# The second layer's scan carries: 16 tiny copies move from ScalarE to GpSimd

## The chip, the cores and the metric

The kernel runs on all 8 NeuronCores of one Trainium2 chip. Each core works on one batch element of 1024 tokens with 128 features, and no core talks to another. The metric is the device time of one execution in microseconds, of the slowest core. Five engines of a core matter here: TensorE (PE), VectorE (DVE), ScalarE (ACT), GpSimd (POOL) and the DMA queue of SyncE (SP). Each runs its own instruction list in order, and they wait for each other with semaphores.

## The reference, cut to what matters

Two layers. Each has a normalised and modulated selective scan (state-space block) with a gated residual, and then a mixture of 8 experts with a gated residual. The part around the change is the scan of the second layer, over 1024 time steps, for 128 features with 16 states each:

```
dt = softplus(dt_param @ W_dt.T + b_dt) + 1e-05
A_disc = exp(-exp(A_log) * dt[..., None])
Bx = Bp[:, :, None, :] * dt[..., None] * xs[..., None]
s = A_t * s + Bx_t          # step by step over time
y = C * s.sum(-1) + D_param * xs
```

The state s at the last time step of a stretch is what the next stretch starts from. All is float32.

## The kernel before

**Tiling.** Time is cut into chunks. The second layer has five, of 128, 256, 256, 256 and 128 steps (`E1`). In each chunk the 128 x 16 feature-state rows are held as 8 blocks, each with two state groups, on 128 partitions. So there are 40 blocks q = 0 to 39, chunk q // 8. For each block four things are done.

1. GpSimd multiplies the input term, `u1_` (line 906): one instruction for both groups, 128x256 elements in the 128-step chunks and 128x512 in the others. Its results go around a ring of three buffers (`UP`), so block q waits until the scan of block q-3 is done. "Product q" is this instruction below.
2. ScalarE computes the decay, `exp1` (line 1071), two instructions of 128x256 (or 128x128), into one of four places in PSUM, in turn. The trace calls these b_rep, u and da0g (two places) after the first layer's tiles that they overlay. Block q waits for scan q-4.
3. VectorE scans, `scan1` (line 1322), two instructions per block, into the ring `sums1` of six (`SP1`). From q = 6 on, scan q waits for `s_carry1` to be at least (q-6)//2 + 1, because it overwrites a ring place whose last column must have been saved.
4. TensorE sums over the states, `sums1_` (line 1613), four blocks at a time.

**The carry copies.** Copy j (`carry1_`, j = 0 to 15) waits until the scans of blocks 2j and 2j+1 are done and copies their last columns, 128x4 elements, from `sums1` to `carry1`. The scans of the next chunk start from these, and the wait of item 3 frees the ring. So scan 6+2j is the first that needs copy j. The last chunk needs no copies, hence 16. In the trace these are the COPY instructions of line 1175.

**Around it.** SyncE spreads dt and dt times x over the partitions by DMA for each chunk (line 699). These transfers wait for `dt1` on VectorE (line 1274) and `dtx1` on GpSimd (line 890). The same engines also carry the first layer's last expert work (lines 1107, 1353, 1675), layer norms (962, 970, 985, 1242, 1249), and the second layer's routing and experts (1117, 1394, 1749, 1758).

**Order.** The order of each engine's instructions is written out by hand in `PLANNED`: each task has a place number in its engine's list, and the lists are sorted by them. Nothing is reordered at run time. An engine that waits holds all that stands behind.

Of the kernel before, what the change touches and what calls it, by code (L numbers as in the profile page):

```python
# [49 lines left out]
E1 = (128, 256, 256, 256, 128)  # L50
A0 = tuple(sum(E0[:c]) for c in range(len(E0)))
A1 = tuple(sum(E1[:c]) for c in range(len(E1)))
N0, N1 = len(E0), len(E1)
IP = SHI // 2
B0 = IP * H0
PH = KPH * IP
PC0 = H0 * KPH
NP0, NP1 = N0 * PC0, N1 * PH
VEC, GPS = range(IP)
# [6 lines left out]
SP0, SP1 = 4, 6  # L66
# [30 lines left out]
def tasks():  # L97

    order = {e: [] for e in ("sp", "pool", "act", "dve", "pe")}

    def put(engine, *names):
        for name in names:
            order[engine].append((name, ()))

    def each(engine, names, *counts):
        for name in names.split():
            for n in np.ndindex(*counts):
                order[engine].append((name, tuple(int(k) for k in n)))

    for name in ("first", "x", "conv0", "mix0", "rows", "x_rest", "mods", "low", "blk1", "moe0"):  # L110
        order["sp"].append(("load", (name,)))
    put("pool", "constants", "constants_rest", "diag_d", "fold_out0", "fold_moe0", "w_conv1", "fold_blk1")
    put("act", "silu_c", "neg_a", "low_rank")
    put("pe", "warm_up", "mods_a", "mods_b", "gate_rows", "low_rank")
    put("dve", "fills", "w_conv0", "mods_a", "mods_b", "gates")
    for pos in range(4):
        for c in range(N1 if pos == 3 else N0):
            small = (("dve", "stats aggr neg_mean"), ("act", "ln_var rstd shift")) if pos else (("dve", "stats aggr var_eps"), ("pool", "rstd shift"))
            for engine, names in small + (("act", "norm hT"), ("pe", "xnT")):
                for name in names.split():  # L120
                    order[engine].append((name, (pos, c)))
    each("pe", "xs0", N0, H0)
    each("pe", "zs0 xdbl0 dtpre0 out0", N0)
    each("act", "xs0 zs0 xdbl0 abs0", N0)
    each("dve", "dt0 ygate0 residual0 shared residual_moe0", N0)
    each("pool", "dtx0", N0)
    each("sp", "rows0 b0 c0", N0)
    each("sp", "dt_rep0 dtx_rep0", N0, H0, KPH)
    each("pe", "spread_b", N0)
    each("dve", "product", NP0)  # L130
    each("pool", "u0", NP0)
    each("act", "exp0v exp0g", NP0, 2)
    each("dve", "scan0v scan0g", NP0, 2)
    each("act", "carry0v carry0g", (N0 - 1) * PC0 // 2)
    each("pool", "hcv hcg", NP0)
    each("pe", "sums0", N0 * B0)
    each("pe", "h1 second0 combine0", N0, 5)
    each("act", "silu_h", N0, 5)
    for c in range(N0):
        for j in range(5):  # L140
            order["act" if j in BY_ACT else "dve"].append(("scale0", (c, j)))
    each("pe", "xz1 dtpre1 xdbl1 cmat out1 combT1 bias1", N1)
    each("act", "xz1 abs1 xdbl1 cmat combT1", N1)
    each("dve", "dt1 cy gate1 residual1 residual_bias1", N1)
    each("pool", "dtx1", N1)
    each("sp", "rows1 b1 store", N1)
    each("sp", "dt_rep1 dtx_rep1", N1, KPH)
    for q in range(NP1):
        order["pool"].append(("u1", (q,)))
    each("act", "exp1", NP1, 2)  # L150
    each("dve", "scan1", NP1, 2)
    each("act", "carry1", (N1 - 1) * PH // 2)
    each("pe", "sums1", NP1 // KPH)
    for c in range(N1):
        for hh in range(2):
            for i in range(E1[c] // P):
                order["pe"] += [("expert1", (c, hh, i)), ("combine", (c, hh, i))]
                order["act" if hh in BY_ACT1 else "dve"].append(("scale", (c, hh, i)))
    for f in range(2):
        for c in range(N1 if f else N0):  # L160
            order["act"] += [(f"softexp{f}", (c,)), (f"softln{f}", (c,))]
            order["pe"].append(("logits", (f, c)))
            order["act"].append(("ex", (f, c)))
            for j in range(NR1 if f else NR0):
                order["dve"].append(("route", (f, c, j)))
    return order
# [19 lines left out]
            126, 127),  # L186
    },
    "pool": {
        "constants": (0,),
        "constants_rest": (1,),  # L190
        "diag_d": (5,),
# [55 lines left out]
        "scale": (340, 384, 391, 407, 408, 426, 428, 431),  # L247
        "softexp0": (7, 45, 70, 129),
        "softln0": (8, 46, 71, 134),
# [91 lines left out]
def plan():  # L341

    order = {}
    for engine, todo in tasks().items():
        seen, at = {}, {}
        for n, (name, args) in enumerate(todo):
            k = seen.get(name, 0)
            seen[name] = k + 1
            at[name, args] = (PLANNED[engine][name][k] if PLANNED else 0, n)
        order[engine] = sorted(todo, key=lambda one: at[one])  # L350
    return order


def adaln_blocks(nc, x_in, w, out):
    order = plan()
    with ExitStack() as ctx:
        def sb(name, shape, dtype=F32):
            return ctx.enter_context(nc.sbuf_tensor(name, shape, dtype))
# [4 lines left out]
        def sem(name):  # L363
            return ctx.enter_context(nc.semaphore(name))
# [21 lines left out]
        w_conv1 = sb("w_conv1", [P, TAPS1, D])  # L386
# [17 lines left out]
        xz1 = zs  # L404
        xdbl = sb("xdbl", [P, 2, CW])
        xdbl1 = sb("xdbl1", [NS, 2, CW])
# [9 lines left out]
        carry1 = sb("carry1", [P, PH, 2])  # L416
# [4 lines left out]
        sums1 = sb("sums1", [P, SP1, 2, CW])  # L421
# [5 lines left out]
        ex = sb("ex", [P, 2, TILES, NE])  # L427
# [26 lines left out]
        for name in ("first", "mods"):  # L454
            pack[name] = of_setup(sum(n for _, n in PACKS[name]))
# [62 lines left out]
        s_u1, s_da1, s_scan1, s_carry1, s_sum1 = (sem(f"s_{n}") for n in ("u1", "da1", "scan1", "carry1", "sum1"))  # L518
# [103 lines left out]
        def run(engine, engine_name, do):  # L622
            for name, args in order[engine_name]:
                do[name](*args)
# [140 lines left out]
        def _(pool):  # L765
# [127 lines left out]
            def u1_(q):  # L893
# [7 lines left out]
                if q < UP:  # L901
# [4 lines left out]
                pool.tensor_tensor(u1[:, (NP0 + q) % UP, :, 0:n], b_rows, dtx_k.unsqueeze(1).to_broadcast([P, 2, n]),  # L906
                                     ALU.mult).then_inc(s_u1, 1)

            run(pool, "pool", {"constants": constants, "constants_rest": constants_rest, "w_conv1": w_conv1_, "fold_out0": fold_out0,
                               "fold_moe0": fold_moe0, "fold_blk1": fold_blk1, "rstd": rstd_, "shift": shift_,  # L910
                               "dtx0": dtx0, "u0": u0, "hcv": hc(VEC), "hcg": hc(GPS), "dtx1": dtx1, "u1": u1_, "diag_d": diag_d_})

# [2 lines left out]
        def _(act):  # L915
# [122 lines left out]
            def exp0(by):  # L1038
                def f(p, i):
                    need_exp()  # L1040
                    c, k, n = p // PC0, p % PC0, E0[p // PC0]
                    if i == 0:
                        act.wait_ge(s_dtrep[c % 2][k // KPH][k % KPH // KPP], done(c, KPP))
                    if p == 0 and i == 0:
                        act.wait_ge(s_neg_a, 2)
                    if i == 0:

                        wait(act, s_scan0[by], p - (DP0 if by == VEC else DAP) + 1)
                    s = 2 * by + i
                    da = da0[:, p % DP0] if by == VEC else da0g[:, p % DAP]  # L1050
                    ins = act.activation(da[:, i, 0:n], dt_rep[:, c % 2, n * k:n * k + n], ACT.Exp, scale=a0[:, k, s:s + 1])  # L1051
                    if i:
                        ins.then_inc(s_da0[by], 1)
                return f
# [109 lines left out]
            def carry0_(by):  # L1164
                def f(j):
                    p, n = 2 * j, E0[2 * j // PC0]
                    act.wait_ge(s_scan0[by], p + 2)
                    act.copy(carry0[:, by, p % PC0:p % PC0 + 2, :], h[:, by, p % HP:p % HP + 2, :, n - 1]
                             ).then_inc(s_carry0[by], 1)
                return f  # L1170

            def carry1_(j):
                q, n = 2 * j, E1[2 * j // PH]
                act.wait_ge(s_scan1, q + 2)
                act.copy(carry1[:, q % PH:q % PH + 2, :], sums1[:, q % SP1:q % SP1 + 2, :, n - 1]
                                ).then_inc(s_carry1, 1)

            run(act, "act", {"silu_c": silu_c_, "neg_a": neg_a, "low_rank": low_rank, "ln_var": ln_var, "rstd": rstd_, "shift": shift_, "norm": norm, "hT": hT,
                             "xs0": xs0, "zs0": zs0, 
                             "xdbl0": xdbl0, "abs0": abs0, "softexp0": softexp0, "softln0": softln0, "exp0v": exp0(VEC), "exp0g": exp0(GPS),  # L1180
                             "exp1": exp1, "ex": ex_, "silu_h": silu_h, "scale0": scale0, "scale": scale, "carry0v": carry0_(VEC), "carry0g": carry0_(GPS), "carry1": carry1_, "xz1": xz1_, "xdbl1": xdbl1_,
                             "abs1": abs1, "softexp1": softexp1, "softln1": softln1, "cmat": cmat, "combT1": combT1_})


# [657 lines left out]
```

## Time and profile before

| | |
|---|---|
| three timed runs, median (lowest to highest) | 262.11 us (261.02 to 268.75) |
| the profiled execution's own time | 255.99 us |
| its span, slowest core (all cores) | 254.2 us (252.3 to 254.2) |
| busy share PE, DVE, ACT, POOL | 84%, 80%, 84%, 73% |
| chain that ended last, largest shares | ACT 39%, PE 18%, issue 12%, POOL 11% |

The span runs from the first to the last instruction of the slowest core. Busy shares are means over the whole span. The second layer's scans lie between 159 and 237 us. A chain is followed back from the last instruction, each time to what released it or to what ran before it on its engine.

### The profile page before, as it was taken

How to read it: one execution, taken by the hardware profiler on the slowest of the kernel's cores; microseconds unless marked ns; L12 is line 12 of the kernel's file. 1: busy time of each engine (PE TensorE's matmuls, PEld its weight loads, DVE VectorE, ACT ScalarE, POOL GpSimd, SP SyncE). 2: the span in 40 equal slices, each digit the busy share in tenths (PEclk: the TensorE clock that was granted, in tenths of full speed). 3: DMA queues.
4: the chain of work that ended last, by engine and by line, in shares of the span. 5: the costliest groups of instructions: out<-in, count | busy, mean ns of one | idle time of the engine just before them, and what ended most of it. 6: DMA issues, size and time to landing. Idle time of an engine off the chain costs nothing.

```text
span 254.2 us, 5274 instructions; the slowest of 8 cores (252.3 to 254.2 us)
## 1 busy us (share of the span) xinstructions
PE 212.3 (84%) x1528; PEld 162.3 (64%) x1528; DVE 203.3 (80%) x503; ACT 213.2 (84%) x572; POOL 184.4 (73%) x183
## 2 busy tenths in 40 slices
PE   7589589884878778868888879978898899889996
PEld 7468458561755558746588658866674656657666
DVE  3264659999999999999998887868488976999741
ACT  2257798999999998999989996999979988987461
POOL 6037699999999999999999999662539614955000
PEclk9999959998599999999999999999999999999999
DMA  5774940485787113820130029200270017320101
GB/s 105 217 183 160 265 113 3 93 200 153 181 203 187 62 41 61 274 60 5 33 73 0 0 68 205 48 0 0 34 219 1 1 48 199 94 52 4 44 0 31
DMA packets 20813, 23.65 MB, mean 93 GB/s; under 512 B 2440, under 2 KB 18352, under 8 KB 20656
## 3 DMA queue, kind: packets, MB, share of 16 engines
q1 hardware_dynamic: 20784, 23.31, 35.7%
q8 instruction: 12, 0.20, 0.3%
q14 instruction: 17, 0.14, 0.2%
HBM read 10.00 MB, written 0.72 MB: 42 GB/s over the span
## 4 chain that ended last, share of the span: by engine, by line
ACT 39%; PE 18%; issue 12%; POOL 11%; DMA 10%; DVE 6%; SPq 2%; ACTq 0%; DVEq 0%; POOLq 0%
POOL sums L881 7%; ACT da0g L1051 4%; ACT da L1051 4%; ACT L924 4%; PE mm L1749 4%; PE mm L1758 4%; ACT da0g L1071 3%; DVE h L1305 3%; POOL u L863 3%; DMA sums<-in_spread 3%; DMA dt_rep<-dt 2%; ACT hw L1107 2%; ACT xn L970 2%; ACT b_rep L1071 2%; PE mm L1664 2%
## 5 line engine op out<-in xcount | busy, mean ns | idle before, releaser
L881 POOL TENSOR_TENSOR sums<-h,c_rep 128x512 f32<-128x512 f32 x64 | 80.1, 1278 | 0.4 <-DVE h L1305 0.3
L863 POOL TENSOR_TENSOR u<-b_sb,dtx_rep 128x512 f32<-128x512 f32 x32 | 40.6, 1282 | 2.9 <-DMA dtx_rep<-dtx 2.7
L1305 DVE TENSOR_TENSOR_SCAN h<-da0g,carry,u 128x256 f32<-128x256 f32 x48 | 33.5, 732 | 1.5 <-issue 0.6
L1305 DVE TENSOR_TENSOR_SCAN h<-da,carry,u 128x256 f32<-128x256 f32 x48 | 33.4, 731 | 0.6 <-POOL sums L881 0.3
L1051 ACT ACTIVATE da<-dt_rep,pack_mix 128x256 f32<-128x256 f32 x64 | 29.3, 500 | 2.7 <-DMA dt_rep<-dt 2.7
L906 POOL TENSOR_TENSOR u<-rep 128x256 f32<-128x256 f32 (+1 forms) x24 | 21.8, 923 | 11.5 <-DVE sums L1322 6.6
L1051 ACT ACTIVATE da0g<-dt_rep,pack_mix 128x256 f32<-128x256 f32 x64 | 28.2, 466 | 0.8 <-DVE h L1305 0.4
L906 POOL TENSOR_TENSOR u<-dtx_rep,dt_rep 128x512 f32<-128x512 f32 x16 | 20.4, 1303 | 8.0 <-DVE sums L1322 5.7
L1285 DVE TENSOR_TENSOR u<-dtx_rep,b_rep 128x512 f32<-128x512 f32 x32 | 21.9, 686 | 3.1 <-DMA dtx_rep<-dtx 2.0
L1649 PE MATMUL mm<-hB,pack_moe 128*128 128x256 f32 x80 | 20.9, 391 | 2.5 <-DVE hw L1353 1.0
L1675 PE MATMUL mm<-hw,ident 128*128 128x128 f32 x144 | 19.6, 282 | 3.2 <-ACT hw L1107 2.0
L1459 PE MATMUL mm<-ident 128*128 128x128 f32 x134 | 20.0, 292 | 2.1 <-DVE sg L1438 1.1
L1459 PEld LDWEIGHTS mm<-ident 128*128 128x128 f32 x134 | 17.8, 202 | 4.9 <-issue 1.8
L1600 PE MATMUL mm<-sums,state_sum 128*32 128x256 f32 x256 | 17.1, 384 | 4.5 <-POOL sums L881 4.5
L1322 DVE TENSOR_TENSOR_SCAN sums<-da0g,carry,u 128x256 f32<-128x256 f32 (+1 forms) x32 | 19.8, 665 | 1.1 <-PE mm L1613 0.5
L1675 PEld LDWEIGHTS mm<-hw,ident 128*128 128x128 f32 x144 | 17.3, 192 | 5.3 <-ACT hw L1107 2.9
L1664 PE MATMUL mm<-pack_moe,h_act 128*128 128x128 f32 x144 | 19.6, 280 | 1.2 <-ACT h_act L1094 1.1
L1664 PEld LDWEIGHTS mm<-pack_moe,h_act 128*128 128x128 f32 x144 | 17.6, 192 | 3.8 <-ACT h_act L1094 2.4
L924 ACT ACT_TABLE_LOAD x15 | 19.2, 1283 | 0.3
L1532 PE MATMUL mm<-hA,w_conv 128*128 128x256 f32 x64 | 16.1, 405 | 2.9 <-ACT hA L985 2.9
L1649 PEld LDWEIGHTS mm<-hB,pack_moe 128*128 128x128 f32 x80 | 14.1, 190 | 6.2 <-DVE ddx L1274 1.4
L970 ACT ACTIVATE xn<-x,shift,rstd 128x128 f32<-128x128 f32 x32 | 14.1, 484 | 3.0 <-POOL shift L843 2.9
(173 smaller groups left out, 512.1 us busy)
## 6 DMA issues: line engine op xcount, KB each, us to landing
dt_rep<-dt SPq DMA_DIRECT2D x32, 128.0 KB, 2.8
dtx_rep<-dtx SPq DMA_DIRECT2D x32, 128.0 KB, 2.9
c_rep<-rows SPq DMA_DIRECT2D x4, 512.0 KB, 4.3
dt_rep<-ddx SPq DMA_DIRECT2D x16, 128.0 KB, 2.7
pack_moe<-in_moe SPq DMA_DIRECT2D x1, 1216.0 KB, 8.5
b_sb<-rows SPq DMA_DIRECT2D x4, 256.0 KB, 3.9
rep<-ddx SPq DMA_DIRECT2D x16, 64.0 KB, 2.1
dtx_rep<-rows SPq DMA_DIRECT2D x2, 512.0 KB, 4.5
```

What stands on the lines that cost most here:

```text
L863: pool.tensor_tensor(u1[:, p % UP, :, 0:n], by_two(b_sb[:, c % 2, 0:2 * n], n), dtx_rep[:, c % 2, n * k:n * k + n].unsqueeze(1).to_broadca ...
L881: pool.tensor_tensor(sums0[:, by, p % SP0, :, 0:n], h[:, by, p % HP, :, 0:n], v, ALU.mult).then_inc(s_hc[by], 1)
L906: pool.tensor_tensor(u1[:, (NP0 + q) % UP, :, 0:n], b_rows, dtx_k.unsqueeze(1).to_broadcast([P, 2, n]), ALU.mult).then_inc(s_u1, 1)
L924: act.preload_act_table_set("natural_log_exp_and_others")
L1051: ins = act.activation(da[:, i, 0:n], dt_rep[:, c % 2, n * k:n * k + n], ACT.Exp, scale=a0[:, k, s:s + 1])
L1285: dve.tensor_tensor(u[:, p % UB, :, 0:n], dtx_rep[:, c % 2, n * k:n * k + n].unsqueeze(1).to_broadcast([P, 2, n]), b_rep[:, 0, :, 0:n], AL ...
L1305: ins = dve.tensor_tensor_scan(h[:, by, p % HP, i, 0:n], decay, step, carry0[:, by, ring, i:i + 1] if c else 0.0, ALU.mult, ALU.add)
L1322: ins = dve.tensor_tensor_scan(sums1[:, q % SP1, i, 0:n], da1(q)[:, i, 0:n], u1[:, (NP0 + q) % UP, i, 0:n], carry1[:, ring, i:i + 1] if c ...
L1459: pe.matmul(mm[:, b, 0:P], ident[:], ident[:], start=True, stop=True)
L1649: ins = pe.matmul(v[:, CW * k:CW * k + n], w1[:, 2 * j + k, :], hB[:, A0[c]:A0[c] + n], start=True, stop=True)
L1664: ins = pe.matmul(v[:, i, k, :], h_act[:, j % 2, k, P * i:P * i + P], w2[:, e, :], start=True, stop=True)
L1675: ins = pe.matmul(acc[:, D * i:D * i + D], ident[:], hw[:, (5 * c + j) % 2, i, k, :], start=(j == 0 and k == 0 and i == 0), stop=(j == 4), ...
```

## The change

The function `carry1_` moves from the ScalarE program to the GpSimd program. It waits for the same semaphore and increments the same one. `act.copy` becomes `pool.tensor_copy`. The 16 places in ScalarE's list are dropped and 16 places in GpSimd's list are added.

```
     "pool": {
+        "carry1": (124.5, 125.5, 126.5, 131.5, 133.5, 133.5, 134.5, 136.5, 138.5, 144.5, 144.5, 144.5, 150.5, 151.5, 151.5, 155.5,),
...
     "act": {
-        "carry1": (267, 272, 276, 310, 313, 315, 320, 325, 332, 367, 368, 369, 389, 393, 394, 406),
...
+            def carry1_(j):
+                q, n = 2 * j, E1[2 * j // PH]
+                pool.wait_ge(s_scan1, q + 2)
+                pool.tensor_copy(carry1[:, q % PH:q % PH + 2, :], sums1[:, q % SP1:q % SP1 + 2, :, n - 1]
+                                ).then_inc(s_carry1, 1)
...
-            def carry1_(j):
-                q, n = 2 * j, E1[2 * j // PH]
-                act.wait_ge(s_scan1, q + 2)
-                act.copy(carry1[:, q % PH:q % PH + 2, :], sums1[:, q % SP1:q % SP1 + 2, :, n - 1]
-                                ).then_inc(s_carry1, 1)
```

With the places of `u1` in GpSimd's list, the copies now stand as follows: copy 0 after product 7, 1 after product 8, 2 after 9, 3 after 13, 4 and 5 after 15, 6 after 16, 7 after 18, 8 after 20, 9 to 11 after 24, 12 after 30, 13 and 14 after 31, 15 after 35.

## Rows read from the trace of the kernel before

**Rows 1.** Cores: span from first to last instruction, mean granted clock of TensorE.

```profile
core 2: 254.2 us, clock 0.973
```

**Rows 2.** Windows: stretch, length, then busy us and instructions of PE, PEld, DVE, ACT, POOL.

```profile
158.00:190.00 32.00, 28.55 (x238) 22.34 (x231) 23.97 (x77) 30.63 (x90) 16.02 (x17) 1.00 0.25 64
190.00:214.00 24.00, 21.77 (x159) 15.12 (x159) 19.64 (x56) 22.21 (x70) 11.81 (x11) 1.00 0.20 53
214.00:233.00 19.00, 16.91 (x118) 10.87 (x116) 17.95 (x43) 16.85 (x59) 14.14 (x15) 1.00 0.27 67
233.00:254.00 21.00, 18.73 (x144) 14.01 (x144) 10.29 (x45) 9.71 (x36) 1.45 (x2) 1.00 0.08 23
```

**Rows 3.** The chain that ended last: start us, us, what.

```profile
180.93 0.72 POOL ddx L890
...
185.58 4.63 DMA rep<-ddx
...
211.71 2.59 DMA dt_rep<-ddx
```

**Rows 4.** Line 1175, the copies: duration ns min/median/max, then who waited for it.

```profile
L1175 ACT COPY carry<-sums x16: 178/190/213, 164.7 to 229.2; 128x4 f32<-128x4 f32 x16
...
  DVE sums L1322: 0.9, 1
```

**Rows 5.** GpSimd's groups by form: busy us, mean ns of one, idle before.

```profile
L906 POOL TENSOR_TENSOR u<-dtx_rep,dt_rep 128x512 f32<-128x512 f32 x16 | 20.4, 1303 | 8.0 <-DVE sums L1322 5.7 <-issue 2.2
...
L838 POOL TENSOR_TENSOR rstd<-var_eps,neg_half 128x2 f32<-128x2 f32 x4 | 2.8, 694 | 10.0 <-DVE neg_mean L1262 10.0
...
L843 POOL TENSOR_TENSOR shift<-neg_mean,rstd 128x2 f32<-128x2 f32 x4 | 0.8, 196 | 0.2
...
L781 POOL MEMSET carry<- 128x16 f32 x1 | 0.1, 111 | 0.0
```

**Rows 6.** Timeline of ScalarE around copy 0: start us, us, what.

```profile
164.67 0.19 ACT L1175 COPY carry<-sums 128x4 f32<-128x4 f32 x1
164.75 0.31 ACT L949 ACTIVATE rstd<-mean_var,eps 128x2 f32<-128x2 f32 x1
```

**Rows 7.** Timelines of GpSimd (products 12 to 15), then VectorE (scans 12 and 14).

```profile
181.61 5.09 POOL L906 TENSOR_TENSOR u<-dtx_rep,dt_rep 128x512 f32<-128x512 f32 x4
...
183.85 0.75 DVE L1322 TENSOR_TENSOR_SCAN sums<-b_rep,carry,u 128x256 f32<-128x256 f32 x1 [0.89 <-ACT carry L1175]
...
188.03 0.75 DVE L1322 TENSOR_TENSOR_SCAN sums<-da0g,carry,u 128x256 f32<-128x256 f32 x1 [0.49 <-PE mm L1613]
```

**Rows 8.** Timelines of GpSimd (products 16 to 20), VectorE (scan 17, statistics), ScalarE.

```profile
190.70 6.30 POOL L906 TENSOR_TENSOR u<-rep 128x512 f32<-128x512 f32 x5 [4.00 <-DMA rep<-ddx]
...
193.34 1.37 DVE L1322 TENSOR_TENSOR_SCAN sums<-u,carry 128x256 f32<-128x256 f32 x2
...
195.57 0.25 DVE L1249 BATCH_NORM_AGGREGATE mean_var<-stats 128x2 f32<-128x6 f32 x2
...
196.02 0.31 ACT L949 ACTIVATE rstd<-mean_var,eps 128x2 f32<-128x2 f32 x1
```

**Rows 9.** Timelines of GpSimd (products 24 to 30), VectorE (scans 25, 31), ScalarE.

```profile
213.55 8.92 POOL L906 TENSOR_TENSOR u<-dtx_rep,dt_rep 128x512 f32<-128x512 f32 x7 [2.19 <-issue]
...
216.60 1.37 DVE L1322 TENSOR_TENSOR_SCAN sums<-u,carry 128x256 f32<-128x256 f32 x2
...
225.85 1.39 DVE L1322 TENSOR_TENSOR_SCAN sums<-da0g,carry,u 128x256 f32<-128x256 f32 x2 [0.47 <-POOL u L906]
...
214.32 0.48 ACT L1071 ACTIVATE b_rep<-dt_rep,pack_mix 128x256 f32<-128x256 f32 x1
...
225.10 0.29 ACT L1175 COPY carry<-sums 128x4 f32<-128x4 f32 x2
225.30 0.47 ACT L1071 ACTIVATE da0g<-dt_rep,pack_mix 128x256 f32<-128x256 f32 x1
```

**Rows 10.** Timeline of TensorE where the tail begins.

```profile
233.04 0.64 PE L1613 MATMUL mm<-sums,state_sum 128*32 128x128 f32 x16 [0.48 <-DVE sums L1322]
233.61 2.95 PE L1749 MATMUL mm<-da,ident 128*128 128x128 f32 x24
```

More of the change, by code:

```diff
@@ L151, in tasks @@
     each("dve", "scan1", NP1, 2)
-    each("act", "carry1", (N1 - 1) * PH // 2)
+    each("pool", "carry1", (N1 - 1) * PH // 2)
     each("pe", "sums1", NP1 // KPH)
@@ L907, in u1_ @@
                                      ALU.mult).then_inc(s_u1, 1)
-            run(pool, "pool", {"constants": constants, "constants_rest": constants_rest, "w_conv1": w_conv1_, "fold_out0": fold_out0,
+            def carry1_(j):
[3 more added lines that the diff above has]
+                                ).then_inc(s_carry1, 1)
+            run(pool, "pool", {"carry1": carry1_, "constants": constants, "constants_rest": constants_rest, "w_conv1": w_conv1_, "fold_out0": fold_out0,
                                "fold_moe0": fold_moe0, "fold_blk1": fold_blk1, "rstd": rstd_, "shift": shift_,
@@ L1180, in _ @@
                              "xdbl0": xdbl0, "abs0": abs0, "softexp0": softexp0, "softln0": softln0, "exp0v": exp0(VEC), "exp0g": exp0(GPS),
-                             "exp1": exp1, "ex": ex_, "silu_h": silu_h, "scale0": scale0, "scale": scale, "carry0v": carry0_(VEC), "carry0g": carry0_(GPS), "carry1": carry1_, "xz1": xz1_, "xdbl1": xdbl1_,
+                             "exp1": exp1, "ex": ex_, "silu_h": silu_h, "scale0": scale0, "scale": scale, "carry0v": carry0_(VEC), "carry0g": carry0_(GPS), "xz1": xz1_, "xdbl1": xdbl1_,
                              "abs1": abs1, "softexp1": softexp1, "softln1": softln1, "cmat": cmat, "combT1": combT1_})
```

## The prediction

> **What bounds the kernel now.** I read the cores first: the slowest spans 254.2 us [rows 1], and the profiled execution took 255.99 us, so 1.8 us lie around the span. Its time is 2.3% under the median of the three timed runs, 262.11 us. My sum is made against 255.99 us, and the difference is then put on 262.11.
>
> The windows come next [rows 2]. The copies lie between 164.7 and 229.2 us [rows 4]. From 158 to 190 us ScalarE is busy 30.63 of 32 us, and from 190 to 214 us 22.21 of 24: it is the tightest engine of both stretches. From 214 to 233 us VectorE is, with 17.95 of 19. In the tail TensorE works 18.73 of 21 us. GpSimd has half of its time free in the first two stretches (16.02 of 32, 11.81 of 24), and a quarter in the third (14.14 of 19).
>
> The chain of waits tells where a gain on ScalarE can reach the end. It runs on ScalarE up to dt of the third chunk, then over GpSimd's product of dt and x at 180.93 and a transfer that ends at 190.21, then on ScalarE again, and over a transfer that ends at 214.30 [rows 3]. The tail starts at 233.04, when TensorE waits 0.48 us for a scan [rows 10] and then works nearly without a break. So a saving counts where it makes ScalarE reach dt of a chunk sooner, or makes scans 31 to 35 sooner. A copy just ahead of work that waits for a transfer saves nothing.
>
> **What is taken from ScalarE.** 16 copies, median 190 ns each [rows 4]. They overlap with what follows: copy 0 starts at 164.67 and the next instruction at 164.75 [rows 6]. Two copies take from 225.10 to 225.30 [rows 9]. So one frees 0.08 to 0.10 us. All 16 together free 16 x 0.09 = 1.4 us by spacing, at most 16 x 0.19 = 3.0 us by duration. By place:
>
> - Copies 0 to 2 lie before dt of the third chunk. Copies 0 and 2 stand back to back with other work. I count these two, 2 x 0.08 = **-0.16 us**; copy 1 stands ahead of an instruction that waits for a result anyway.
> - Copies 3 to 5 stand ahead of a transfer that ends at 190.21. What ScalarE gains there it waits away. **0.**
> - Copies 6 to 8 offer 0.27 us from 191 to 196 us, on the way to dt of the fourth chunk. But the layer norm at 196.02 needs statistics that VectorE ends at 195.57 + 0.25 = 195.82 [rows 8]. How much is kept is a matter of scan 17, below.
> - Copies 9 to 11 stand ahead of the decay at 214.32, which starts 0.02 us after its transfer has landed [rows 3, 9]. **0.**
> - Copies 12 to 14 stand ahead of the last decay of block 31. It would start at 225.10 less 0.08 instead of 225.30, that is 0.28 us earlier. Scan 31 at 225.85 begins when this decay is ready: product 31, which the row names as releaser, had been done for over a us. **-0.28 us**, and this goes through scans 31 to 35 to the start of the tail.
>
> **What is put on GpSimd.** No row shows its copy of 128x4. The nearest below is its memset of 128x16, 0.11 us. Above it is the `pow` on 128x2, 0.69 us, and nearest in kind is the multiply on 128x2, 0.196 us [rows 5]. I take **0.20 us**, since like the copy it reads little and computes little. The bounds are 0.11 and 0.69. [...] GpSimd's total grows by 16 x 0.20 = 3.2 us, into idle time. What counts is which product is made late, and whether a scan was waiting for it:
>
> - Copies 0 to 2. Copy 0 can run as soon as product 7 is done, before scan 6 needs it. Products 9 and 10 slip by up to 0.4 us, but VectorE does other work until 171.8. **0.**
> - Copy 3 is now behind product 13. Today scan 12 waits 0.89 us for copy 3 in ScalarE's list and starts at 183.85 [rows 7]. Four products take 5.09 us from 181.61, so product 13 ends near 184.16, the copy at 184.36, and scan 12 starts near 184.45: 0.6 us **later** than today. Product 15 waits for scan 12 and ends near 187.4; copy 4, which scan 14 needs, at 187.6. Scan 14 starts at 188.03 because it waits 0.49 us for TensorE [rows 7]. So the loss ends there. Were this wait gone, 0.1 to 0.6 us would show; even then product 16 waits 4.00 us for its transfer until 190.70, and scan 16 with it. **0.**
> - Copy 6 stands between products 16 and 17. The five take 6.30 us from 190.70, so product 17 ends near 193.24, and scan 17 starts at 193.34 with nothing idle before it [rows 8]. With 0.20 us more, scan 17 starts near 193.48, +0.14 us. The statistics then end at 195.96, and the norm of 196.02 starts near 196.07. So the 0.27 us that ScalarE offered is lost and **+0.05 us** is added. Copies 7 and 8 delay products 19 to 21, which are over 0.5 us ahead of their scans.
> - Copies 9 to 11 delay product 25 by 0.60 us: it starts at 215.4 and ends at 216.7, and scan 25 moves from 216.60 to 216.75, +0.15 us [rows 9]. Product 25 also waits for the scan that copy 11 needs, long done here. The later products catch up behind scans that wait for decays. Scan 31 is set by ScalarE. **0.**
> - Copies 12 to 15: products 31, 32 and 36 move by 0.2 to 0.6 us. Product 31 would end near 224.6, before scan 31 needs it. **0.**
>
> No DMA moves with the copies, and SyncE's list is untouched. Of its transfers only those of `dtx1` wait for GpSimd, and each `dtx1` waits for VectorE, not for products or copies in front.
>
> **Sum.** -0.16 - 0.28 + 0.05 = -0.39, say **-0.4 us**: 255.6 us for the profiled execution, and 262.11 - 0.4 = **261.7 us** against the median. That is 0.15%. A measurement of this kernel can tell about 2% from no change, 5.2 us.
>
> **A rule that speaks against GpSimd.** Seven products in a row take 8.92 us from 213.55, 1.27 each [rows 9]. The first ran while VectorE had no scan, the rest under scans with a carry operand. The spacing is the same as under full scanning in the four from 181.61, also 1.27 us [rows 7]. So a read of GpSimd isn't held by these scans. The Trainium skill (SBUF — State Buffer, "Who interferes with whom") says that a VectorE instruction with two SBUF inputs blocks a GpSimd instruction that reads SBUF, for its whole length. If a scan's carry counted as a second such input, a copy could wait one scan instruction. By these rows it doesn't.
>
> **Rivals.**
>
> 1. *ScalarE is the bound throughout.* For it: its busy shares and the 39% of the chain. Then all that it is freed of counts: -1.4 us by spacing, -3.0 by duration, 260.7 to 259.1 us. Against it: the transfers at 190.21 and 214.30 and the tail on TensorE. Chance 0.10.
> 2. *Dear copies, late products (slower).* A wait for GpSimd takes the place of ScalarE's time. The copy takes 0.69 us like the `pow` [rows 5]. The deciding place is copy 6 ahead of product 17 and copies 9 to 11 ahead of product 25. At 0.69, scan 17 starts 0.6 later and its norm 0.55. Three copies delay product 25 by 2.07 us, to end at 218.2. Products 26 to 30 follow back to back; product 31 comes after copy 12 and ends at 226.5, copies 13 and 14 at 227.9, and product 32 at 228.6, some 0.9 us late for its scan. Together +0.55 + 0.9 - 0.16 = +1.3 us, 263.4 us. It turns from gain to loss at about 0.35 us per copy. For it: GpSimd's small instructions differ by six times. Against it: the 196 ns of the multiply. Chance 0.13.
> 3. *Copies as long as a product* or a long hold. At 1.3 us the same walk gives product 31 starting near 227.6, and scan 32 at 232.3 instead of 227.7: with +1.25 at scan 17 about +5.7 us, 267.8 us. Chance 0.02.
> 4. *Copies held by scans.* 0.20 + 0.73 us, one scan instruction, is 0.93 us per copy. Between the two cases above that gives some +3 us, 265 us. This is what the SBUF rule would do if a scan counted. Chance 0.03.
>
> My forecast, within 1 us of -0.4, has 0.72.
>
> **Range and chances.** The costs alone give 259.1 to 265. But the executions shown go from 255.99 to 268.75 us for one and the same kernel, and a median of a few can fall anywhere inside. With that I take 255.8 to 266.5; the extremes beyond are the 2 in 10. Faster by over 2%: 0.03, from the spread alone, since no case reaches -5.2 us. Slower by over 2%: 0.05, of which 0.02 are rival 3. Within 2%: 0.92.
>
> **What would show it.** In the changed profile: 16 GpSimd COPY instructions near 0.2 us (step "0.20"). Scan 12 starting 0.6 us after where it stands now relative to product 12, with copy 3 as releaser, and scan 14 still waiting for TensorE. Scan 17 at 0.1 to 0.2 us after product 16's end plus a product. ScalarE with 3.0 us less busy time. The decay at 214.32 still right behind its transfer. The last decay of block 31 about 0.3 us sooner relative to the chunk's first. Copies over 0.35 us, or VectorE idle for GpSimd in line 1322 by more than 2 us in all, would make me wrong on the slow side; a start of the tail over 1.4 us earlier, on the fast side.

## The result

The changed kernel took 261.75 us in the median of 20 executions (260.98 to 263.24). The kernel before took 261.81 us, also of 20 (255.98 to 268.75). The medians are the same within 0.1 us. My 261.7 lies on them, but by luck: I had taken 0.4 us off a median of three runs, 262.11 us, and the median of 20 is 0.3 us lower. And the recorded ratio, changed to before, is 1.0163, with a 95% interval of 1.0124 to 1.0202: slower, where I had forecast no change with a lean to faster. It compares the executions that count as fast on each side, and on the side of before those were only two, of 255.98 and 259.05 us, while the 13 of the changed kernel average 261.65 us and none of its executions was under 260.98. The clocks of those two aren't on record, but those of other executions are, and they show what most likely sets the two apart. This is the changed kernel's profiled execution, 262.24 us:

```profile
core 0: 260.5 us, clock 0.862
core 1: 259.9 us, clock 0.866
core 2: 253.6 us, clock 0.973
core 3: 253.0 us, clock 0.979
```

One program, one execution, and two of the cores are 7 us faster than the other two shown. In the profile of before all eight cores stood at 0.966 or above [rows 1 is one of them]. The profile page's clock row, 40 slices of the span, tenths of full speed, of core 0:

```profile
PEclk9989957888677888888888888888899999999999
```

and of core 2, same execution:

```profile
PEclk9979979999599999999999999999999999999999
```

From the 8th slice to the 29th TensorE of core 0 was granted about 0.8 of its full speed (and less in three slices), while it was mostly 80% busy or more. Core 2 did the same work at full speed but for a few slices. So the two kernels can be compared only between cores at the same clock.

**The changed engine.** The copies now stand under line 912:

```profile
L912 POOL COPY carry<-sums x16: 182/192/226, 165.5 to 228.7; 128x4 f32<-128x4 f32 x16
...
  DVE sums L1322: 1.6, 1
```

They take 192 ns on GpSimd, against 190 on ScalarE [rows 4]; I had taken 0.20 us. VectorE waits once for them, now 1.6 us instead of 0.9. GpSimd, then VectorE, of core 2 around copy 3, as in [rows 7]:

```profile
184.72 0.19 POOL L912 COPY carry<-sums 128x4 f32<-128x4 f32 x1
184.86 1.27 POOL L906 TENSOR_TENSOR u<-dtx_rep,dt_rep 128x512 f32<-128x512 f32 x1
186.68 1.27 POOL L906 TENSOR_TENSOR u<-dtx_rep,dt_rep 128x512 f32<-128x512 f32 x1 [0.55 <-DVE sums L1322]
187.89 0.32 POOL L912 COPY carry<-sums 128x4 f32<-128x4 f32 x2
190.67 1.27 POOL L906 TENSOR_TENSOR u<-rep 128x512 f32<-128x512 f32 x1 [2.46 <-issue]
...
185.14 0.75 DVE L1322 TENSOR_TENSOR_SCAN sums<-b_rep,carry,u 128x256 f32<-128x256 f32 x1 [1.55 <-POOL carry L912]
...
189.24 1.39 DVE L1322 TENSOR_TENSOR_SCAN sums<-da0g,carry,u 128x256 f32<-128x256 f32 x2 [0.49 <-PE mm L1613]
```

Copy 3 is behind product 13, scan 12 waits for it, product 15 waits 0.55 us for scan 12, and scan 14 still waits 0.49 us for TensorE. The copy starts at 184.72 and the next product at 184.86, so a copy costs GpSimd 0.14 us from start to start.

**By stretch.** All traces hold all eight cores, and the scans of line 1322 are landmarks. The table gives the us between the starts of scans (31-35end runs to the end of scan 35, the tail from there to the last instruction, and the sum from scan 0 to there), as means over the cores whose TensorE ran at full speed over the whole stretch. For before these are 12 cores of two executions, for the changed kernel 14 of three; the last rows are experiments told below, with 7, 4 and 4 cores of one execution each. The intervals of the sum take the cores as independent.

```
              0-8   8-12  12-16 16-17 17-24 24-25 25-31 31-35end  tail    sum
before       12.45 12.08   7.70  1.31 21.88  1.30  9.14     7.04 21.29  94.19 +-0.24
changed      12.26 12.74   7.47  1.37 21.78  1.30  8.82     7.26 21.29  94.28 +-0.33
places       12.26 11.17   8.67  1.31 21.77  1.30  8.85     7.25 21.30  93.88 +-0.16
last four    12.45 12.07   7.73  1.31 21.76  1.30  8.74     7.24 21.29  93.89 +-0.32
no copies    12.16 11.26   8.61  1.31 21.79  1.30  8.91     7.01 21.28  93.63 +-0.21
```

Most of these repeat to 0.05 us from core to core. Only 12-16 (7.0 to 8.3 in before and changed), 17-24 and 25-31 vary more, and 31-35 on one core. So the trace tells changes of 0.1 us at single places, though the whole can't tell 0.3.

### The profile page after: what moved, and what is told of

Its sections match the earlier page's. It is cut to its first block, busy times and chain, and to the rows that moved or that the text cites. A ratio compares the mean times of both kernels' runs of the same rounds, so it can differ in the third digit from the quotient of the medians.

```text
span 260.5 us, 5274 instructions; the slowest of 8 cores (253.0 to 260.5 us)
## 1 busy us (share of the span) xinstructions
PE 233.2 (90%) x1528; PEld 178.6 (69%) x1528; DVE 204.2 (78%) x503; ACT 212.0 (81%) x556; POOL 186.7 (72%) x199
## 4 chain that ended last, share of the span: by engine, by line
PE 36%; ACT 19%; POOL 14%; issue 12%; DMA 8%; DVE 8%; SPq 2%; DVEq 0%; POOLq 0%; ACTq 0%
POOL sums L881 7%; POOL u L863 4%; PE mm L1675 4%; PE mm L1664 4%; PE mm L1649 4%; PE mm L1749 4%; PE mm L1758 3%; PE mm L1600 3%; DMA sums<-in_spread 3%; PE mm L1532 2%; DVE h L1305 2%; PE mm L1459 2%; ACT da0g L1057 2%; DMA rep<-ddx 2%; ACT da L1057 2%
## 5 line engine op out<-in xcount | busy, mean ns | idle before, releaser
L1649 PE MATMUL mm<-hB,pack_moe 128*128 128x256 f32 x80 | 24.6, 447 | 1.1 <-DVE comb L1435 0.7
L1459 PE MATMUL mm<-ident 128*128 128x128 f32 x134 | 22.6, 319 | 0.1
L1459 PEld LDWEIGHTS mm<-ident 128*128 128x128 f32 x134 | 20.3, 226 | 3.0 <-issue 2.1
L1664 PE MATMUL mm<-pack_moe,h_act 128*128 128x128 f32 x144 | 22.2, 306 | 0.2
L1664 PEld LDWEIGHTS mm<-pack_moe,h_act 128*128 128x128 f32 x144 | 20.5, 218 | 2.5 <-issue 1.0
L1532 PE MATMUL mm<-hA,w_conv 128*128 128x256 f32 x64 | 19.8, 475 | 2.6 <-ACT hA L991 2.6
L1675 PEld LDWEIGHTS mm<-hw,ident 128*128 128x128 f32 x144 | 19.8, 215 | 2.8 <-ACT hw L1113 1.3
L1600 PE MATMUL mm<-sums,state_sum 128*32 128x256 f32 x256 | 19.8, 440 | 1.4 <-POOL sums L881 1.3
L1649 PEld LDWEIGHTS mm<-hB,pack_moe 128*128 128x128 f32 x80 | 16.6, 223 | 5.6 <-DVE comb L1435 1.1
L1532 PEld LDWEIGHTS mm<-hA,w_conv 128*128 128x128 f32 x64 | 15.1, 242 | 5.5 <-issue 2.8
```

What stands on the lines that cost most here:

```text
L1459: pe.matmul(mm[:, b, 0:P], ident[:], ident[:], start=True, stop=True)
L1532: ins = pe.matmul(v[:, CW * m:CW * m + n], w_conv0[:, k, P * m:P * m + P], hA[:, o:o + n], start=(k == 0), stop=(k == TAPS0 - 1))
L1600: ins = pe.matmul(v[R * k:R * k + R, CW * m:CW * m + n], state_sum[:], sums0[:, by, (KPH * group + k) % SP0, i, 0:n], start=False, stop=(b ...
L1649: ins = pe.matmul(v[:, CW * k:CW * k + n], w1[:, 2 * j + k, :], hB[:, A0[c]:A0[c] + n], start=True, stop=True)
L1664: ins = pe.matmul(v[:, i, k, :], h_act[:, j % 2, k, P * i:P * i + P], w2[:, e, :], start=True, stop=True)
L1675: ins = pe.matmul(acc[:, D * i:D * i + D], ident[:], hw[:, (5 * c + j) % 2, i, k, :], start=(j == 0 and k == 0 and i == 0), stop=(j == 4), ...
```

## The experiments

**The kernel before against itself, and the changed kernel again.** No edit in either. Both in one job, on one chip, with 35 executions of before.

> The kernel before against itself, as a control. Theory A (the 1.6% between the two kernels comes from the granted clock, which is 0.97 on some cores and 0.87 on others in one and the same execution, and not from the copies): median within 0.5% of the kernel before, near 261.8 us; but among its executions some core spans near 253.5 us at a clock near 0.97 and some near 259 us at a clock near 0.87. Rival B (the copies on GpSimd themselves cost 1.6%): the kernel before has no core at 0.87, or far fewer than the changed one.

> The changed kernel once more. Theory A: median within 0.5% of the kernel before; its cores at a clock near 0.97 span 253.3 us in the mean, 0.4 us less than those of the kernel before at the same clock (253.7), its cores at 0.87 near 259. Rival B: 1.2% to 2.0% slower again, or its cores at 0.97 span 257 us or more. Rival C (the copies bring the lower clock about): the share of cores at 0.87 is at least 20 percentage points above that of the kernel before in the same job.

Measured: the kernel before against itself 261.16 to 261.17 us, ratio 0.9992 (0.9913 to 1.0070). The changed kernel 260.89 us, ratio 0.9951 (0.9852 to 1.0051), one time 256.15. The kernel before, too, had cores at both clocks within one execution:

```profile
core 3: 255.1 us, clock 0.980
core 4: 258.0 us, clock 0.876
core 5: 258.9 us, clock 0.872
...
core 7: 253.2 us, clock 0.973
```

The share of cores under 0.90 was 25% for each of the two kernels, 38% in the 35 shared executions of before. Executions with no core under 0.955: 5 of 35, 2 of 12, and 4 of 12 for the changed kernel, which had 0 of 20 in the first comparison. Cores above 0.955 spanned 253.99 +- 0.18 us in the shared executions of before (mean of executions, 95%) and 253.82 +- 0.32 in the changed kernel: -0.17 +- 0.37 us. Rivals B and C fall, and A stands. Nearly every execution's time is set by a core at the lower clock, so these count too. Cores between 0.84 and 0.90 spanned 259.04 +- 0.35 us in before and 258.70 +- 0.43 in the changed kernel.

**The changed kernel a third time**, on another chip, beside "last four" below.

> The changed kernel a third time, on whatever chip the job gets. Theory A: median within 0.5% of the kernel before in the same job, and the cores at a clock near 0.97 span 0 to 0.6 us less. Rival B (the copies cost 1.6%): 1.2% slower or more.

Measured: 262.10 us against 262.14, ratio 0.9997 (0.9967 to 1.0028). Here 73% of its cores and 79% of those of before were under 0.90, and neither kernel had one execution free of them. Cores above 0.955: -0.35 +- 0.79 us. So the share of cores at the lower clock went with the job and chip, from 25% to 79%, and not with the kernel. Weighted together, the two repeats give **-0.20 +- 0.34 us** at full clock. At the lower clock this job gives +0.21 +- 0.27 us, and the two repeats together **+0.10 +- 0.24 us**.

**No copies at all.**

```
-                        dve.wait_ge(s_carry1, min((q - SP1) // 2 + 1, (N1 - 1) * PH // 2))
-                    if c:
-                        dve.wait_ge(s_carry1, ((c - 1) * PH + ring) // 2 + 1)
```

with the 16 copies dropped from ScalarE's list.

> The copies and the waits for them are left out on every engine, so that the scans of later chunks start from zero (the state is not handed on). This is the most that moving them could ever bring. Theory A (sum of the prediction, ScalarE's time is mostly hidden): at equal clock 0.5 to 1.0 us less than the kernel before: 0.16 + 0.28 us, 0.27 us from copies 6 to 8, and nothing lost at scan 12. Rival D (ScalarE is the bound throughout): 1.4 to 3.0 us less.

Measured: 261.01 us, ratio 1.0020 (0.9923 to 1.0117); cores above 0.955: -0.75 +- 0.33 us. That is A's range. Even without copies, and without the waits for them, ScalarE's freed time is mostly not seen. So no placement of them on any engine can be expected to gain more than this 0.75 +- 0.33 us.

**Other places in GpSimd's list.**

```
-        "carry1": (124.5, 125.5, 126.5, 131.5, 133.5, 133.5, 134.5, 136.5, 138.5, 144.5, 144.5, 144.5, 150.5, 151.5, 151.5, 155.5,),
+        "carry1": (124.5, 125.5, 126.5, 128.5, 133.5, 133.5, 135.5, 136.5, 138.5, 143.5, 143.5, 143.5, 150.5, 151.5, 151.5, 155.5,),
```

> As the changed kernel, with five of the copies at other places of GpSimd's list: copy 3 before product 12 instead of after 13, copy 6 after product 17 instead of before it, copies 9 to 11 before product 24 instead of after it. Theory A: scan 12 waits under 0.3 us for anything, scan 17 starts 1.3 us after scan 16; at equal clock 0 to 0.4 us less than the changed kernel. Rival E (products made late are what the change costs, 1 us or more): 1 us or more less than the changed kernel.

Measured: 261.02 us, ratio 0.9932 (0.9854 to 1.0010); cores above 0.955: -0.24 +- 0.36 us against before, 0.07 less than the changed kernel beside it. GpSimd, then VectorE, of core 2: copy 3 at 173.44 is made long ahead.

```profile
173.44 0.19 POOL L912 COPY carry<-sums 128x4 f32<-128x4 f32 x1
179.31 0.73 POOL L890 TENSOR_TENSOR ddx<-ddx,zs 128x256 f32<-128x256 f32 x1 [5.67 <-DVE ddx L1274]
179.99 5.06 POOL L906 TENSOR_TENSOR u<-dtx_rep,dt_rep 128x512 f32<-128x512 f32 x4
...
181.32 0.75 DVE L1322 TENSOR_TENSOR_SCAN sums<-b_rep,carry,u 128x256 f32<-128x256 f32 x1
...
186.31 1.39 DVE L1322 TENSOR_TENSOR_SCAN sums<-da0g,carry,u 128x256 f32<-128x256 f32 x2 [0.49 <-PE mm L1613]
```

Scan 12 waits for nothing, and the stretch 8-12 is 1.57 us shorter than in the changed kernel. But scan 14 waits for TensorE as ever, and 12-16 is 1.20 us longer. What is left is 0.37 us, and most of that isn't the work of the places, as the part on the prediction shows. Stretch 16-17 is back at 1.31. Rival E falls: late products are worth at most 0.4 us in all, not 1.

**Three copies for one on ScalarE, and on GpSimd.** Two added copies go to a spare tile at each of the 16 places, on ScalarE of the kernel before, and on GpSimd of the changed one:

```
+                for k in range(2):
+                    act.copy(spare[:, 2 * q + 2 * k:2 * q + 2 * k + 2, :], sums1[:, q % SP1:q % SP1 + 2, :, n - 1])
```

> The kernel before, with each of the 16 copies made three times on ScalarE (the two added ones go to a spare tile). 32 more instructions at 0.09 us spacing are 2.9 us of ScalarE. Theory A (only copies 0 and 2, 6 to 8 and 12 to 14 stand where ScalarE's time counts): on cores with a clock near 0.97 the stretch from scan 0 to scan 8 grows by 0.3 to 0.6 us, from scan 25 to scan 31 by 0.3 to 0.6 us, the span by 0.9 to 1.4 us. Rival D (ScalarE is the bound throughout): the span grows by 2.9 us or more.

> The changed kernel, with each copy made three times on GpSimd. A copy takes 0.14 us from start to start in the changed kernel, so each place grows by 0.28 us, 4.5 us in all. Theory A (late products are absorbed by transfers and by decays): scan 12 starts 0.28 us later, scan 17 0.28 us, scan 25 0.3 to 0.9 us, and the span of the cores at a clock near 0.97 grows by 0.2 to 0.8 us against the changed kernel. Rival 2 of the prediction (products made late decide): 1.3 us or more; at 0.42 us per copy it should stand beyond its turning point of 0.35.

Measured on ScalarE: 263.07 us against 262.02, ratio 1.0039 (1.0015 to 1.0063); cores above 0.955 **+2.40 +- 0.73 us**. That is more than A's 0.9 to 1.4 and less than D's 2.9, though the interval takes in D's lower end. At the lower clock it is +1.15 +- 0.38 us, which is A's range and excludes D's. By stretch, 0-8 grew by about 0.5 us (13.98 against 13.46, both on cores at the lower clock, the latter six of the kernel before and of "last four"), 25-31 by about 0.4, and 17-24, to which I had given at most the time of copies 7 to 8, by 0.9 (22.7 on most cores against 21.8, at full clock by then). The windows are core 2's scans 17 to 24, before and then with three copies, and then its scan 24 with three copies:

```profile
193.30:215.30 22.00, 20.60 (x148) 13.51 (x146) 18.33 (x55) 20.30 (x64) 10.52 (x10) 1.00 0.25 66
...
198.80:221.50 22.70, 20.87 (x150) 14.12 (x149) 18.35 (x54) 21.15 (x74) 11.25 (x10) 1.00 0.26 66
...
221.53 1.39 DVE L1325 TENSOR_TENSOR_SCAN sums<-b_rep,carry,u 128x256 f32<-128x256 f32 x2 [0.48 <-ACT b_rep L1072]
```

The fourth busy column is ScalarE: 20.30 us before, 21.15 with three copies, and the stretch is 0.7 us longer. Scan 24 waits 0.48 us for its decay, while on 8 of the 12 cores of before it waited under 0.1 us. Yet the relief of that stretch by the change brought nothing that can be told: the means differ by 0.10 +- 0.14 us, by a few cores of before on which scan 24 waited, and the medians are equal at 21.77. VectorE's next product for dt (line 1274) shows the same. It starts 13.7 us after scan 17 before and in the changed kernel, 13.6 without copies, and 14.1 on most cores with three. So loading ScalarE costs at once there, and freeing it gives nothing. What is next seems to be TensorE, 20.60 of 22 us busy: VectorE's expert work just ahead of scan 24 (line 1394) waits for it 0.57 and then 0.17 us, alike before, in the changed kernel and without copies. No run freed TensorE, so this is my reading.

Measured on GpSimd: 262.45 us against 262.02, ratio 1.0008 (0.9969 to 1.0048); cores above 0.955 -0.10 +- 0.68 us against before, +0.1 against the changed kernel's -0.20. At the lower clock it is +0.38 +- 0.36 us against before. Rival 2 of the prediction falls. The late products are seen, GpSimd and VectorE of core 1 behind copies 9 to 11:

```profile
216.00 0.18 POOL L915 COPY carry<-sums 128x4 f32<-128x4 f32 x1
216.15 3.78 POOL L907 TENSOR_TENSOR u<-dtx_rep,dt_rep 128x512 f32<-128x512 f32 x3
...
215.68 1.39 DVE L1325 TENSOR_TENSOR_SCAN sums<-b_rep,carry,u 128x256 f32<-128x256 f32 x2
217.46 1.39 DVE L1325 TENSOR_TENSOR_SCAN sums<-u,carry 128x256 f32<-128x256 f32 x2 [0.39 <-POOL u L907]
```

Scan 25 waits 0.39 us for its product (24-25: 1.69 instead of 1.30), scan 12 is 0.28 us later (8-12: 13.02). Scan 17 wasn't 0.28 us later as expected: 16-17 was 1.41 in the mean of the two cores, against 1.37. But 12-16 shrinks to 7.03 and 25-31 to 8.67, so from scan 0 to the end the two full-clock cores took 94.53 us, 0.25 more than the changed kernel for 4.5 us of added copies.

**The copies on VectorE.** Each copy right behind the second scan of its pair, as `dve.tensor_copy`.

> The copies made by VectorE, each right behind the second scan of its pair, so that no other engine is asked for them. Theory A: scan 12 waits for no copy, so the stretch from scan 8 to scan 12 is 11.2 us instead of 12.07, but 16 copies of 0.1 to 0.25 us on VectorE, which is the tightest engine from 214 to 233 us, add 1 to 3 us: 0.5 to 2.5 us slower than the kernel before at equal clock. Rival F (a copy on the scanning engine costs nothing, since it waits for no one): within 0.3 us of the kernel without copies.

Measured: 266.76 us in four executions, ratio 1.0168 (1.0120 to 1.0217); cores above 0.955, only in two of the executions, +3.1 +- 1.4 us, and those at the lower clock +3.3 +- 0.7 us. Rival F falls, and A's upper bound of 2.5 is passed. The stretch 8-12, expected at 11.2 us, took 12.72 on core 5. The trace shows a cause I hadn't thought of. The copies' durations are 169/171/1319 ns (min/median/max), and on core 5 three of the 16 took over 1.1 us. VectorE, then GpSimd, of core 5:

```profile
183.48 1.32 DVE L1441 COPY carry<-sums 128x4 f32<-128x4 f32 x1
...
184.85 0.73 DVE L1316 TENSOR_TENSOR_SCAN sums<-b_rep,carry,u 128x256 f32<-128x256 f32 x1
...
182.23 3.80 POOL L906 TENSOR_TENSOR u<-dtx_rep,dt_rep 128x512 f32<-128x512 f32 x3
```

The copy starts while GpSimd's products 12 to 14 run back to back, and ends at 184.80, 0.03 us after the end of the second of them at 184.77. On core 0 one took 2.17 us, over two products. A VectorE copy whose start falls within a product is held to a product's end. The Trainium skill (SBUF — State Buffer, "Who interferes with whom") says that VectorE's `copy` can enter a mode with two ports that needs the pair shared with GpSimd, and that whoever issues second blocks for the whole instruction; the trace agrees, with up to 2.28 us instead of 0.17. But there the trace goes beyond the page: on cores 0, 2 and 4 a copy was held over a second product as well, which started 0.9 to 1.0 us after the copy. The scans show nothing of the kind, as the prediction read from [rows 9].

**Only the last four copies on GpSimd.** Copies 0 to 11 stay with ScalarE at the places of before, 12 to 15 stand with GpSimd as in the changed kernel.

```
+        order["act" if j < 12 else "pool"].append(("carry1", (j,)))
```

Copies 12 to 15 also wait for the copy before them, since two engines now increment one semaphore.

> Only copies 12 to 15 are made by GpSimd, at the changed kernel's places; copies 0 to 11 stay with ScalarE at their old places. Theory A (the gain of scan 31 is ScalarE's time before the last decay of block 31, and part of it goes back to TensorE): on cores at full clock scan 0 to 8 takes 12.45 and scan 8 to 12 12.07 us as before, scan 25 to 31 about 0.25 us less than the 9.15 of before, scan 31 to the end of scan 35 about 7.2 instead of 7.04 us; span 0.1 to 0.3 us less. Rival G (the longer stretch after scan 31 comes from the late products 25 to 31 behind copies 9 to 11): 7.04 us again, so the whole gain reaches the tail.

Measured: 262.06 us against 262.14, ratio 0.9995 (0.9963 to 1.0027); cores above 0.955 -0.31 +- 0.77 us. By stretch: 12.45 and 12.07 at the front as before, 25-31 8.74 instead of 9.14, and 31-35 7.24 instead of 7.04. Copies 9 to 11 weren't on GpSimd here, so late products don't make the 7.24. Rival G falls. ScalarE and TensorE of core 2 of the changed kernel show what does:

```profile
224.23 0.36 ACT L1168 COPY combT<-mm 8x256 f32<-8x256 f32 x1 [0.47 <-PE mm L1733]
224.50 0.47 ACT L1077 ACTIVATE da0g<-dt_rep,pack_mix 128x256 f32<-128x256 f32 x1
...
223.81 0.38 PE L1733 MATMUL mm<-ident,comb 128*8 128x128 f32 x2 [0.78 <-ACT da L1123]
224.03 1.06 PE L1749 MATMUL mm<-da,ident 128*128 128x128 f32 x8
224.92 1.88 PE L1758 MATMUL mm<-pack_blk,hB 128*128 128x512 f32 x4
226.73 1.07 PE L1613 MATMUL mm<-sums,state_sum 128*32 128x256 f32 x16
```

The decay of 224.50 follows its predecessor at once, where two copies stood between [rows 9]. So scan 31 gets its decay sooner by the copies' time. But TensorE waits for ScalarE's expert work (0.78 us) and then runs from 224.03 to 227.80 without a break, the sum over blocks 28 to 31 among it. It isn't sooner by what the scan is sooner, and scan 33 stands in VectorE's list behind a product (line 1373) that starts when this sum ends. So some 0.20 of the gain go back. That it goes by TensorE is read from the traces; no run took TensorE's work away.

## Why the prediction was right or wrong

**The step that failed is the one on range and chances**, and with it the base of the sum, more than any one place of the change. I wrote that the executions "go from 255.99 to 268.75 us for one and the same kernel, and a median of a few can fall anywhere inside". And I wrote: "My sum is made against 255.99 us, and the difference is then put on 262.11." The clocks that I had were those of one execution, all eight at 0.966 or above. I took the spread as one cloud, and carried a sum from one part of it to the other. But the spread is made of cores at two clocks. The slowest of eight decides, so nearly every execution shows 261 to 262, and the few with no core at the lower clock show 256 to 259. The profile of before was such a rare one. A comparison that rests on those can come out at 1.016 when one side has two of them in 20 and the other none; the same kernel in a later job had 4 in 12. I gave slower by over 2% a chance of 0.05 and none to an apparent slowdown of this kind. That the interval of 1.0124 to 1.0202 excludes 1 isn't the work of the copies: two repeats gave 0.9951 and 0.9997, and full-clock cores -0.20 +- 0.34 us. Nor did the sum carry over. At the lower clock 0-8 gains 0.09 instead of 0.19 us (13.37 against 13.46) and 8-12 loses 0.74 instead of 0.66 (12.86 against 12.12), and the spans give +0.10 +- 0.24 us, which excludes -0.39. What brings the lower clock about on a core in one execution and not in the next stays open; no run here changed it on purpose.

**The terms of the sum**, against the stretches at full clock, with two of them mis-sized:

- Copies 0 to 2 on ScalarE: -0.16 forecast, -0.19 measured (0-8).
- Copy on GpSimd 0.20 forecast, 0.192 measured by duration, 0.14 by spacing.
- Scan 12 later by 0.6 forecast, 0.66 measured (8-12). That "the loss ends there", at scan 14's wait for TensorE, was wrong. The wait is there, again 0.49 us, but what TensorE did before had moved too: scan 14 came 16.84 us after scan 8 instead of 16.25, the same within 0.07 us on every full-clock core. Expert work of VectorE (line 1353) stands behind scan 13, and TensorE waits for it. I took the wait as slack, when its end was tied to the scan that had become late. The cover I named second, the transfer before block 16, took nearly all of it. On 12 of the 14 cores scan 16 starts within 0.04 us of the end of product 16, and product 16 at most 0.13 us after the last landing of its transfers; only on two does scan 16 start right behind scan 15.
- All the same scan 16 was 0.43 us later in the mean. This is the first term mis-sized, 0 in the sum. That last landing came 18.74 us after scan 8 instead of 18.32 (+0.41 +- 0.29), though its transfers were issued at the same times. With the landings that it had, the changed kernel would have gained only 0.02 us from scans as early as before. With the landings of before, late scans would have cost some 0.18 us (both estimates from these times). "Places" had landings at 18.39, and that is most of its 0.37 us. Whether the change delays the landing is open: on the two full-clock cores with three copies on GpSimd it came at 18.11 and 18.51 us.
- Scan 17: +0.14 forecast, +0.06 measured (16-17). The spacing of 0.14 instead of 0.20 explains the difference.
- ScalarE's 0.27 us from 191 to 196: nothing forecast to be kept, and nothing measured beyond noise (17-24).
- Scan 25: +0.15 forecast, 0.00 measured. Copies 9 to 11 delayed product 25 by about 0.4 us, but scan 24 stands behind VectorE's own expert work, and product 25 still ended 0.2 to 1 us before scan 25. Three times the copies made it 0.39.
- Scan 31: -0.28 forecast, -0.32 measured (25-31). That this "goes through scans 31 to 35" is the second term mis-sized: +0.22 came back in 31-35 (+0.18 without one core that took 7.85), to TensorE.

The sum forecast was -0.39. At full clock the stretches give +0.09 +- 0.4, the spans -0.20 +- 0.34. Neither tells the change from nothing, and the spans don't tell it from -0.39.

**The rivals.** *ScalarE is the bound throughout* was 1.4 to 3.0 us: the kernel without copies gives at most 0.75, so it falls as a gain. As a loss it is nearer to the truth: 32 more copies, 2.9 us by spacing, cost 2.4 us at full clock and 1.15 at the lower. *Dear copies, late products* falls by the copy's 0.192 us, and at three times the copies it brought 0.1 to 0.4 us, not a turn to +1.3. *As long as a product* and *held by scans* don't occur on GpSimd; the hold is real, but the other way round, for a VectorE copy.

## What to carry to other kernels

Before two times are compared, read the clock of every core in both: where eight cores run one program and the slowest counts, a 1.6% step may be the clock of some cores and not the change, and cores at the same clock still tell tenths of a microsecond by stretch. A saving on the busiest engine isn't worth what the same load would cost: here +2.9 us of tiny copies on ScalarE cost 1.15 to 2.4 us, and taking 1.4 us away brought at most 0.75, as a transfer or TensorE was next. A mean over cores can move by when a transfer lands, so look at what each core waits for before a change is blamed. When a step moves to another queue, look at which long instruction it lands behind; one copy behind one product cost 0.66 us at its place.

## What the hardware showed that I had not expected

A copy of 128x4 costs the same on GpSimd (192 ns) as on ScalarE (190 ns), and 171 ns on VectorE. But on VectorE it was held up to 2.28 us by GpSimd products of 1.3 us, while the same copy on GpSimd was never longer than 273 ns in any trace, beside VectorE's scans. One execution of one program had cores at a mean clock of 0.98 and of 0.86 side by side, with spans 7 us apart. And the lower clock came by pairs of cores: in the 194 executions of the changed kernel's first comparison and of all the experiments, cores 0 and 1, 2 and 3, 4 and 5, 6 and 7 were always both above or both below 0.90, while the two pairs of a die differed in 172 of 388 cases.
